# Decoder block: the second normalisation in halves, and queries and row turns of later pairs moved into the cross-attention loop

**Profile.** The page is one execution under the profiler, slowest core; times in us unless marked ns, Lnnn a source line. Parts: engine busy times, 40 slices in busy tenths (PEclk is TensorE's granted clock), DMA queues, the critical chain, the costliest instruction groups (busy, mean ns, idle before and its releaser), DMA issues. The chain is left out here.

```text
span 456.9 us, 12986 instructions
## 1 busy us (share of the span) xinstructions
PE 397.2 (87%) x4865; PEld 295.4 (65%) x4865; DVE 342.5 (75%) x1634; ACT 192.8 (42%) x368; POOL 122.5 (27%) x159
## 2 busy tenths in 40 slices
PE   8999999998699999999998537887969697978777
PEld 4477777765257666676778124777757586767776
DVE  3899999984434444453656799999999999999560
ACT  1465555564624343343464305342443625242420
POOL 1232222240000000000000151573928284573500
PEclk9999999997899999999999556696786959695786
DMA  8990000021569999999300000000000000000000
GB/s 245 424 422 27 0 0 0 1 93 41 230 210 382 422 423 419 426 426 417 153 0 2 0 1 4 4 11 4 2 13 2 12 1 11 1 12 3 13 3 12
DMA packets 9041, 55.65 MB, mean 122 GB/s; under 512 B 788, under 2 KB 4372, under 8 KB 4628
## 3 DMA queue, kind: packets, MB, share of 16 engines
q1 hardware_dynamic: 8852, 54.46, 29.9%
q10 hardware_dynamic: 144, 0.59, 0.4%
HBM read 54.14 MB, written 0.92 MB: 120 GB/s over the span
## 5 line engine op out<-in xcount | busy, mean ns | idle before, releaser
L1271 PE MATMUL PS<-placed,AR 128*128 128x16 f16 x896 | 54.6, 192 | 15.0 <-DVE AR L940 15.0
L1271 PEld LDWEIGHTS PS<-placed,AR 128*128 128x128 f16 x896 | 53.9, 106 | 18.1 <-DVE AR L940 18.1
L768 DVE TENSOR_REDUCE max<-PS 128x1 f32<-128x1500 f32 x16 | 27.5, 1720 | 43.8 <-PE PS L1138 43.8
L1272 PE MATMUL PS<-placed,AR 128*128 128x16 f16 x896 | 54.5, 192 | 0.0
L1272 PEld LDWEIGHTS PS<-placed,AR 128*128 128x128 f16 x896 | 54.0, 107 | 0.0
L348 POOL TENSOR_TENSOR xn<-xn,cexp 128x1280 f16<-128x1280 f16 x14 | 33.5, 2391 | 65.1 <-DVE cand L880 59.1
L333 POOL TENSOR_SCALAR idf<-idx 128x64 f32<-128x64 uint16 x14 | 3.4, 244 | 164.9 <-DVEq L896 164.7
L1161 PE MATMUL PS<-AR 125*64 125x128 f32 x768 | 45.5, 275 | 0.0
L1161 PEld LDWEIGHTS PS<-AR 125*64 125x64 f32 x768 | 41.4, 137 | 2.1 <-issue 0.2
L1241 PE MATMUL PS<-XT,KB 128*128 (+1 forms) x112 | 29.9, 414 | 10.3 <-ACT AR L590 10.0
L869 DVE FIND_INDEX8 idx<-val,PS 128x8 uint16<-128x32 f32 x224 | 37.6, 184 | 0.0
(11 more groups left out here) (141 smaller groups left out, 831.7 us busy)
## 6 DMA issues: line engine op xcount, KB each, us to landing
AR<-ctx SPq DMA_DIRECT2D x16, 1536.0 KB, 8.9
AR<-ctx_t SPq DMA_DIRECT2D x10, 1500.0 KB, 9.5
XT<-ctx_t SPq DMA_DIRECT2D x6, 1500.0 KB, 9.6
KB<-pack_b SPq DMA_DIRECT2D x1, 1280.0 KB, 28.7
XA<-pack_q SPq DMA_DIRECT2D x1, 1024.0 KB, 4.7
out<-res SPq DMA_DIRECT2D x7, 128.0 KB, 1.8
KA<-pack_a ACTq DMA_DIRECT2D x1, 578.0 KB, 4.7
XA<-x SPq DMA_DIRECT2D x2, 224.0 KB
```

The costliest lines, as they stand in the source:

```text
L768: ch.did(nc.vector.tensor_reduce(max2[:, :], PS[:, 0:NG, 0:TG * ROWS], AX.XY, ALU.max))
L1271: mm(o, pick_u[:, n, :], b_hi[:, :, n], start=True, stop=False)
L1272: last = mm(o, pick_u[:, n, :], b_lo[:, :, n], start=False, stop=True)
```

**Old kernel.**

- median of three: 458.45 us
- the profiled execution's time / its span: 458.68 us / 456.9 us
- TensorE busy: 397.2 us, 87%
- VectorE busy: 342.5 us, 75%
- ScalarE busy: 192.8 us, 42%
- GpSimd busy: 122.5 us, 27%
- HBM read: 54.14 MB
- scores of pair 0, first start: 111.3 us
- maximum of the first pair / of the last pair, start: 114.1 us / 232.4 us

**Reference program.**

```python
# x (32, 56, 128), ctx_1024 (32, 1500, 128)
x = x + attn(layernorm(x), w_qkv, w_proj, b_proj)            # 16 heads of 8, rotary positions
x = x + xattn(layernorm(x), ctx, ctx, wq, wk, wv, w_proj, b) # one softmax over 1500 keys
x = x + ffn(layernorm(x), ...)                               # batch norm, top-8 of product keys, 8192 experts

def xattn(xq, xk, xv, wq, wk, wv, w_proj, b_proj):
    q = xq @ wq; k = xk @ wk; v = xv @ wv
    attn = softmax((q @ k.T) * 16 ** -0.5)
    return (attn @ v) @ w_proj + b_proj
```

**Modification.** The first half (pairs 0 to 7) is aggregated in step 13 and normalised in steps 14 and 15, the second (8 to 15) after self-attention; before, it was 12 pairs and then 4. The folding matmuls move from step 15 to step 13, into other PSUM columns. The first turn of four pairs and the first queries move from step 16 to step 15, and pair 0's scores into step 16, ahead of the last products of self-attention. Pair 1's scores follow step 17 with nothing between. The queries of pairs 4 to 7 come after pair 0's probability transposes; row turns and queries of pairs 8 to 15 become extra items behind the sums of steps 1 to 4. VectorE adds the second bias in two halves. TensorE starts with five instead of seven filling matmuls, and two fillings move behind a scores call.

```diff
-        X_BANK = 5
-        Q_BANKS = (0, 4, 3, 4)
+        X_BANKS = (5, 5, 4, 4)
+        Q_BANKS = (0, 4, 4, 4)
+        HALF = PAIRS // 2
...
 # ScalarE, step(p) of self-attention
-                if at(p, PAIRS - 1):
-                    deviations(0, PAIRS - 4, 1)
+                if at(p, PAIRS - 3):
                     act.wait_ge(s["folded"], 2)
...
+                if at(p, PAIRS - 2):
+                    deviations(0, HALF, 1)
...
-                if at(p, PAIRS):
-                    rows_copy(0)
-                if at(p, PAIRS + 1):
-                    rows_copy(1)
...
+                if at(p, PAIRS - 1):
+                    rows_copy(0)
...
-                if at(p, PAIRS):
+                if at(p, PAIRS - 1):
                     queries_copy(0)
...
 # ScalarE, after self-attention
+            exps(0, 0)
+            rows_copy(1)
+            deviations(HALF, PAIRS, 2)
+            table_ahead(1, ACT.Exp)
+            prob_copies(0)
             queries_copy(1)
-            rows_copy(2)
-            deviations(PAIRS - 4, PAIRS, 2)
-            queries_copy(2)
-            table_ahead(1, ACT.Exp)
-            exps(0, 0)
-            rows_copy(3)
-            queries_copy(3)
-            prob_copies(0)
             exps(1, 1)
...
+            for p, last in ((1, rows_copy), (2, queries_copy), (3, rows_copy), (4, queries_copy)):
+                step(p, p % 2)
+                last(2 + (p - 1) // 2)
+            with act.Fori(0, 2) as i:
...
 # VectorE
+            def step1(p, par):
+                if at(p, PAIRS + 1):
+                    maximum(0)
...
+                if at(p, PAIRS - 3):
+                    aggregates(0, HALF)
+                    variances("ln_var", 0, HALF)
                 if at(p, PAIRS - 2):
-                    aggregates(0, PAIRS - 4)
-                    variances("ln_var", 0, PAIRS - 4)
-                if at(p, PAIRS - 1):
                     dve.wait_ge(s["ln_std"], 1)
-                    inverse(0, PAIRS - 4)
+                    inverse(0, HALF)
                     layer_norm(x1, 0, 4)
                 if within(p - 2):
                     residual1(p - 2)
-                if at(p, PAIRS):
-                    layer_norm(x1, 4, 8)
+                if at(p, PAIRS - 1):
+                    layer_norm(x1, 4, HALF)
...
+            self_attention(dve, step1, ch, 2 * 4)
+            aggregates(HALF, PAIRS)
+            variances("ln_var", HALF, PAIRS)
             dve.wait_ge(s["ka2_in"], 16)
+            second_bias(0, HALF)
             dve.sem_inc(s["x2_done"], 1)
             maximum(1)
             prob_copy(0, 0)
+            dve.wait_ge(s["ln_std"], 2)
+            inverse(HALF, PAIRS)
+            layer_norm(x1, HALF, PAIRS - 4)
...
+            step(1, 1)
+            step(2, 0)
+            layer_norm(x1, PAIRS - 4, PAIRS)
+            step(3, 1)
+            second_bias(HALF, PAIRS)
+            step(4, 0)
...
 # TensorE, step(p) of self-attention
-                if at(p, PAIRS):
+                if at(p, PAIRS - 1):
                     turn_four(0)
-                if at(p, PAIRS + 1):
-                    turn_four(1)
                 if within(p - 2):
                     project1(p - 2)
                 if within(p - 1):
                     prob_transposes(p - 1, 1 - par)
+                if at(p, PAIRS):
+                    scores(0, (0, 1, 2))
                 if within(p + 1):
                     values(p + 1, 1 - par)
                 if within(p - 1):
                     products1(p - 1, 1 - par)
+                if at(p, PAIRS - 1):
+                    queries(0)
                 if at(p, PAIRS):
-                    queries(0)
-            self_attention(pe, step)
+                    turn_four(1)
...
 # TensorE, after self-attention
-            scores(0, (0, 1, 2))
+            self_attention(pe, step)
+            scores(1, (0, 1, 2))
+
+            pe.wait_ge(s["t_copied"], 2)
+            prob_turns(0)
             queries(1)
-            turn_four(2)
-            queries(2)
-            turn_four(3)
-            queries(3)
-            scores(1, (0, 1, 2))
-
-            pe.wait_ge(s["t_copied"], 4)
-            pe.wait_ge(s["q2_copied"], 4)
-            prob_turns(0)
             pe.wait_ge(s["x1_done"], PAIRS)
             sums(0)
...
                 prob_turns(p)
                 sums(p)
+                if p in (1, 3):
+                    turn_four(2 + p // 2)
+                elif p in (2, 4):
+                    queries(1 + p // 2)
```

More of the change, by code:

```diff
@@ L456, in step @@
                     softmax(p - 1, 1 - par)
-                if at(p, PAIRS - 1):
-                    deviations(0, PAIRS - 4, 1)
+                if at(p, PAIRS - 3):
                     act.wait_ge(s["folded"], 2)
                     for n, dst in enumerate((A2, Wvp)):
-                        nc.scalar.activation(dst[:, :], bank(0, n * 128, n * 128 + 128), ACT.Copy).then_inc(s["fold_copied"], 1)
+                        nc.scalar.activation(dst[:, :], bank(5, 256 + n * 128, 384 + n * 128), ACT.Copy).then_inc(s["fold_copied"], 1)
+                if at(p, PAIRS - 2):
+                    deviations(0, HALF, 1)
                 if within(p - 2):
                     att_copy(p - 2)
-                if at(p, PAIRS):
-                    rows_copy(0)
-                if at(p, PAIRS + 1):
-                    rows_copy(1)
                 if within(p):
@@ L489, in rows_copy @@
                 act.wait_ge(s["t_psum"], g + 1)
-                nc.scalar.activation(xl2T[:, g * BANK:(g + 1) * BANK], bank(X_BANK), ACT.Copy).then_inc(s["t_copied"], 1)
+                nc.scalar.activation(xl2T[:, g * BANK:(g + 1) * BANK], bank(X_BANKS[g]), ACT.Copy).then_inc(s["t_copied"], 1)
             def queries_copy(g):
@@ L529, in step @@
                 exps(p + 1, 1 - par)
-            with act.Fori(0, 3) as i:
+            for p, last in ((1, rows_copy), (2, queries_copy), (3, rows_copy), (4, queries_copy)):
+                step(p, p % 2)
+                last(2 + (p - 1) // 2)
+            with act.Fori(0, 2) as i:
                 for j in range(4):
-                    step(4 * i + (j + 1), (j + 1) % 2)
+                    step(4 * i + (j + 5), (j + 5) % 2)
             step(13, 1)
@@ L730, in residual1, with maximum @@
                 pair_stats(x1, p)
-            def step(p, par):
+            def maximum(p):
+                dve.wait_ge(s["s2_psum"], p + 1)
+                ch.did(nc.vector.tensor_reduce(max2[:, :], PS[:, 0:NG, 0:TG * ROWS], AX.XY, ALU.max))
+                ch.wait()
+                nc.vector.tensor_scalar_mul(nb2[:, :], max2[:, :], -0.25).then_inc(s["m2_ready"], 1)
+            def step1(p, par):
+                if at(p, PAIRS + 1):
+                    maximum(0)
                 if at(p, -1):
@@ L789, in normalise, with second_bias @@
                 nc.vector.tensor_scalar(o2, bank(7, 0, 128), inv2[:, par:par + 1], None, ALU.mult).then_inc(s["o2_ready"], 1)
[L791 to L795, removed]
+            def second_bias(p0, p1):
+                half = x1[:, p0:p1, :]
+                dve.wait_ge(s["ln_done"], p1 // 4)
+                ch.did(nc.vector.tensor_tensor(half, half, wa("bias2").rearrange("p (o c) -> p o c", o=1).to_broadcast([128, p1 - p0, C]), ALU.add))
+                ch.wait()
+            self_attention(dve, step1, ch, 2 * 4)
+            aggregates(HALF, PAIRS)
+            variances("ln_var", HALF, PAIRS)
             dve.wait_ge(s["ka2_in"], 16)
-            ch.did(nc.vector.tensor_tensor(x1, x1, wa("bias2").rearrange("p (o c) -> p o c", o=1).to_broadcast([128, PAIRS, C]), ALU.add))
-            ch.wait()
+            second_bias(0, HALF)
             dve.sem_inc(s["x2_done"], 1)
@@ L807, in step @@
                 prob_copy(p, par)
-            with dve.Fori(0, 3) as i:
+            step(1, 1)
[4 more added lines that the diff above has]
+            step(4, 0)
+            with dve.Fori(0, 2) as i:
                 ch.enter(i, 4 * 3)
                 for j in range(4):
-                    step(4 * i + (j + 1), (j + 1) % 2)
-            ch.leave(3)
+                    step(4 * i + (j + 5), (j + 5) % 2)
+            ch.leave(2)
             step(13, 1)
@@ L984, in _ @@
             pe.wait_ge(s["ground_done"], 1)
-            keep_busy(7)
+            keep_busy(5)
             pe.wait_ge(s["ka_in"], 16)
@@ L1059, in fold_projections @@
             def fold_projections():
-                pe.wait_ge(s["rope_ready"], PAIRS)
-                mm(bank(0, 0, 128), wa("xwq"), wa("xwk"), **one).then_inc(s["folded"], 1)
-                mm(bank(0, 128, 256), wa("xwv"), wa("xproj"), **one).then_inc(s["folded"], 1)
+                mm(bank(5, 256, 384), wa("xwq"), wa("xwk"), **one).then_inc(s["folded"], 1)
+                mm(bank(5, 384, 512), wa("xwv"), wa("xproj"), **one).then_inc(s["folded"], 1)
             def fold_keys(n0, n1):
@@ L1077, in turn_four @@
                     pe.wait_ge(s["vx_ready"], 2 * PAIRS)
```

(22 more changed lines are left out.)

**After the run.** The edit saved 0.62% of the run time.

The changed kernel takes 456.63 us (median of 12, 455.21 to 457.88), the kernel before 459.15 us beside it (median of 12). The ratio is 0.9938, with a 95% interval of 0.9919 to 0.9956: 0.6% faster. The predicted time was 450.0 us.

What follows compares the result with a forecast made beforehand. The prediction took a chain between the two attentions to set the time, then TensorE to pace the loop: about 11 us gained, about 2.3 given back, net about 8.5, giving 450.0 us, range 446.5 to 454.0.

Steps and rivals of the forecast that it cites:

- the chain between the attentions: Pair 0's scores through pair 0's sums, said to set the time; sums end near 122 us instead of 132.8, gaining about 11 us.
- pair 0's scores end near 109 us: End of self-attention: pair 0's scores run in the wait for its last probability copies and end near 109 us.
- the chain between pair 0's maximum and pair 1's scores: Between the attentions: maximum, last normalisation, projection and exponential follow one another from near 109 us; pair 1's scores start near 114.
- Pair 1's scores end near 117 us, because they should find full clock: Between the attentions: pair 1's scores start near 114 us, 10 us earlier, and end near 117 at full clock or nearly.
- 0.6 us each, about 2.3 us: Cross-attention steps 1 to 4: two turns and two queries added there give back about 2.3 us at full clock.
- forecast gain of 8.5: Whole kernel: net gain of about 8.5 us, from about 11 gained between the attentions and about 2.3 given back.
- TensorE, not the loads, sets the steps: Cross-attention loop: TensorE paces the steps; loads start earlier by as much, so their 422 GB/s still suffices.
- The slow end of the forecast: Full DMA engines leave TensorE waiting, its clock at 0.51 for some thirty microseconds: about 462 us; 0.06 chance of slower.

**Why the prediction was wrong.**

**What made the kernel 0.6% faster.** It is the start of self-attention, which the prediction left out. The change drops two filling matmuls (matmuls that compute nothing and keep TensorE busy) before the first projection and moves others behind a call of scores; self-attention then begins 1.3 us earlier (pair 0's maximum at 16.34 instead of 17.62 us). With only this part put back, the kernel took 459.39 us, a ratio of 0.9988 (0.9968 to 1.0009) to the kernel before the change, where the whole change has 0.9938 (0.9919 to 0.9956). In that profile the lag behind the changed kernel is 1.1 us at first and 2.4 us at pair 0's cross-attention maximum; in between TensorE's granted clock stood at 0.50 without a break from about 100.3 to 113.9 us, so part of this gain seems to hang on where the clock falls. The restructuring between the attentions, which the prediction was about, is worth nothing measurable as it stands: with the old start, it brought pair 1's cross-attention maximum 3.3 us forward, and pair 15's came 1.6 us later.

**Why the restructuring brought nothing: two things.** First, it shortens the chain between the attentions by less than it could, because TensorE works at half clock there. The layer norm of the first four pairs now stands on VectorE ahead of the last normalisations of self-attention. TensorE idles 2.67 us for the turn of pair 13, is busy 0.61 us of 3.5, and then works at 0.50, the 1.2 GHz level, for most of what is left of self-attention. The kernel before had such a stretch too, from about 100.6 to 107.4 us, so this is less a new loss than one that the forecast held for none. Filling matmuls in that wait and in one more kept the clock at 1.00 and brought pair 0's maximum from 113.97 to 110.55 us. Second, the turns and queries that were moved into the loop cost 3.9 us there, since TensorE sets its steps: with them left out the loop was 3.9 us shorter (104.8 against 108.7 us, from pair 1's maximum to pair 15's; 103.8 before the change).

**The step that failed: "pair 0's scores end near 109 us".** They ended at 114.0 us, where they had ended before the change. The prediction took the waits of self-attention's end from the old order and placed the moved items into them at no cost. It left out the normalisations ahead of VectorE's last work, the clock that falls in the wait they make, and that the copy of the first queries stands on ScalarE ahead of pair 15's exponential (107.11 instead of 103.45 us). With fillings, that copy moved, and GpSimd's fills held back, all together, the maximum of pair 0 started at 108.35 us and the kernel took 450.40 us, a ratio of 0.9794 (0.9765 to 0.9824), where 450.0 us had been predicted. Of the 5.6 us by which this moved the maximum, the clock accounts for 3.4 (the fillings alone), GpSimd's work for 1.0 and the place of the copy for 1.2. The last two are read off the profile with fillings alone and the one with all three edits, both with the clock at 1.00 up to that maximum: the turn of pair 13 came 1.0 us earlier, and ScalarE's copy ahead of pair 14's projection 2.2 us earlier. Without fillings these two edits showed no such gain in the profiles, in which the clock stayed at 0.50 longer: the copy moved alone left pair 0's maximum at 114.12 us, GpSimd's work held back alone at 115.63. With the copy moved alone three of six executions took 451.5 to 451.6 us all the same, and the other three 457 to 459.3; what was different in the fast ones is open.

So the chain between pair 0's maximum and pair 1's scores was read rightly (4.74 us, 5 forecast); what was missing was the delay ahead of it and the clock. That the time then comes to 450.4 us, so near the forecast, is partly luck: it holds the gain of the start, which the forecast did not have, against dearer extra items and a stretch behind the loop that is longer than the changed kernel's.

**"Pair 1's scores end near 117 us, because they should find full clock".** They took 4.33 us instead of 2.7, and their maximum started at 123.08 us. TensorE idles around the last turn and projection, and the clock fell again: 0.72 on average from 116 to 122 us. With fillings in that place they took 2.74 us, and with GpSimd's work held back alone, where the clock happened to stand at 1.00 from 116 to 122 us, 2.73: 1.6 us of the miss are the clock's.

**The extra items, "0.6 us each, about 2.3 us".** These are the turns and queries of pairs 8 to 15, now in steps 1 to 4 of the loop; a mis-sized term. A turn of four pairs added 0.73 us to a step (8.16 against 7.43) and a query matmul of 512 columns 1.20 us (8.63), together 3.9 us: 1.6 us more. The trace before had the size: one query matmul took 1.12 us at full clock (at 113.99 us) and 2.07 us at the half clock (at 121.78 us).

**The sum, in the profiles.** Pair 1's maximum is 6.1 us later than forecast (123.08 against 117), and the extras cost 1.6 us more: 7.7 us. The last maximum is indeed 7.8 us later than the old 232.4 us less the forecast gain of 8.5. Behind it the changed kernel took 223.4 us and the old one 224.5, which gives back 1.1 us: 6.7 us, and the measured time is 6.6 us over the forecast. Why that last stretch is 1.1 us shorter is not shown.

**What was right.** TensorE, not the loads, sets the steps, and a start 7 us earlier is kept to the end of the loop (last maximum 224.52 instead of 231.73 us). The slow end of the forecast, loads that leave TensorE waiting, did not come about.

**A further leak.** What the loop gains is partly lost behind it. With fillings the last maximum came 3.3 us earlier and the median fell 1.3 us; with the extra items left out 3.1 us, and the median fell 0.3 us, though one of its four executions took 451.77 us and kept the gain. In both profiles the stretch behind the last maximum took 2.4 to 2.5 us more than in the changed kernel, though its work is the same, and 2.1 us more with all delays taken away. With fillings 1.4 us of it arise at once: the same matmuls, up to there with the same busy times, met the fall of the clock earlier (0.67 against 0.91 in the same 6 us). That the fall comes at another point of the same sequence fits the Trainium skill, "TensorE: Matmul & The Clock Gate", Part 1: The HAM clock gate, by which the activity window behind the clock is free-running and does not start anew with the kernel; no run here shows that window itself. Why the fall is earlier in these runs and not in others is not shown further, nor what the remaining 1 us is.

**What to carry to other kernels.**

Before items are moved into an engine's waits, look at what the wait ahead of it becomes: much of an overlap's gain can go to TensorE's clock (here 3.4 and 1.6 us, of 7.2 us that pair 1's maximum could still be moved), and a few matmuls that compute nothing, placed in the longest waits, tell in one run whether it did. An item moved into a loop that TensorE paces costs its full length there, and its size should be read off its own row. When a change has a small side edit at the start, measure it apart: here nothing of the gain was left without it.

**What the runs showed of the hardware.**

A short idle time was enough. In a wait of 2.67 us TensorE's clock went to 0.50, and with the wait cut to 1.57 us it did too; in both it was down before the wait ended. In the kernel before it fell at about 100.6 us, with no wait over 0.9 us in the 8 us before. Filled, it stayed at 1.00 from 96 to 111 us. The two stretches at 0.50 in the changed kernel, some 7 and 3 us long, cost 3.4 us of the way to pair 0's maximum.

VectorE was held up by GpSimd. These are GpSimd's iotas in the changed kernel, beside the four normalisations at 96.22 us:

```profile
95.97 1.01 POOL L323 IOTA iota_v<- 128x1024 uint16 x1
...
97.01 1.29 POOL L325 IOTA iota_c<- 128x1280 uint16 x1
```

Alone a normalisation of 128x128 takes 0.34 us. The first of the four began inside the first iota and took 0.83 us, the third began 0.03 us after the long iota and took 1.33 us, and each ended 0.07 us behind its iota; with GpSimd's work moved away the four took 1.12 instead of 2.22 us. The Trainium skill, "SBUF — State Buffer", section Who interferes with whom, says that a `tensor_scalar` can take a pair of ports that GpSimd shares, and that whoever comes second is blocked altogether; the two ends just behind the iotas agree. The hold-up moves along with GpSimd's work: where its fill was held back until self-attention had ended, together with all other delays taken away, a VectorE instruction that had taken 0.17 us took 0.85 us beside the fill.

The same kernel can come out at two times. With the copy moved on ScalarE, three executions took 451.5 to 451.6 us at a mean clock of 0.879 and three others 457 to 459 us at 0.850 to 0.865, so a median of few executions says little there.
